# A gated cross-attention and FFN block: query products that read PSUM, keys of four tiles by one-hot matmuls, transfers in another order

**Profiler page.** One profiled execution on the slowest core, in us unless ns is written; L12 is line 12 of the kernel. 1 busy time (PEld: TensorE's weight loads), 2 busy tenths in 40 slices (PEclk: granted clock), 3 DMA queues, 4 the chain that ended last, 5 costly groups with the idle time before them and its releaser, 6 DMA issues.

```text
span 349.1 us, 5925 instructions
## 1 busy us (share of the span) xinstructions
PE 288.9 (83%) x1894; PEld 231.2 (66%) x1894; DVE 287.7 (82%) x503; ACT 221.0 (63%) x476; POOL 140.1 (40%) x97
## 2 busy tenths in 40 slices
PE   5940768879939969787969989899999989999993
PEld 4720547569829858687858889644444468888882
DVE  1216099979999999999999963889999879999993
ACT  1520265736664757741655454799889969999990
POOL 1054084695676855676654530022432500110000
PEclk9995699989987989998989999999999999999999
DMA  7259979998456463566273000011122100345535
GB/s 236 70 178 390 385 224 398 363 337 278 171 188 242 143 244 120 219 241 240 84 251 149 2 2 0 2 61 60 63 82 99 60 0 2 60 65 79 97 62 120
DMA packets 13044, 52.93 MB, mean 152 GB/s; under 512 B 1870, under 2 KB 4438, under 8 KB 8534
## 3 DMA queue, kind: packets, MB, share of 16 engines
q0 software_dynamic: 5616, 37.23, 33.1%
q1 hardware_dynamic: 5919, 14.67, 11.6%
q10 hardware_dynamic: 1487, 0.76, 0.7%
HBM read 41.64 MB, written 11.21 MB: 151 GB/s over the span
## 4 chain that ended last, share of the span: by engine, by line
PE 41%; DVE 38%; DMA 11%; issue 5%; POOL 2%; ACT 2%; ACTq 0%; DVEq 0%; SPq 0%; POOLq 0%
PE bank L1047 16%; PE bank L1014 15%; DVE prod L1120 15%; DVE bank L1126 7%; DMA xres<-in_x_dram 4%; DMA kv<-kv_rows,row 4%; PE bank L836 4%; DVE xres L1172 3%; PE bank L844 2%; DVE xmax L1178 2%; DMA ctx_ld<-in_ctx_dram 2%; DVE bn L1090 1%; DVE srec L1150 1%; DMA kv_rows<-kvrow 1%; PE bank L788 1%
## 5 line engine op out<-in xcount | busy, mean ns | idle before, releaser
L1120 DVE TENSOR_TENSOR prod<-kv,q 128x1024 f32<-128x1024 f32 x32 | 66.3, 2071 | 11.4 <-DMA kv<-kv_rows,row 11.4
L836 PE MATMUL bank<-ident,kv 128*128 128x128 f32 x512 | 67.6, 296 | 7.9 <-POOL kv L400 6.9
L836 PEld LDWEIGHTS bank<-ident,kv 128*128 128x128 f32 x512 | 66.0, 212 | 10.3 <-POOL kv L400 9.0
L400 POOL TENSOR_TENSOR kv<-kv,pr 128x2048 f32<-128x2048 f32 (+1 forms) x16 | 58.0, 3626 | 32.1 <-DVE pr L1156 32.0
L732 ACT ACTIVATE hidden<-bank,bin__58,zscale 128x512 f32 x64 | 49.3, 778 | 4.9 <-issue 1.2
L1014 PE MATMUL bank<-xhi,win 128*128 128x512 f16 x128 | 48.5, 379 | 0.3 <-DVE xhi L1353 0.3
L1014 PE MATMUL bank<-xlo,win 128*128 128x512 f16 x128 | 48.5, 379 | 0.1
L1427 DVE SCALAR_TENSOR_TENSOR hlo<-hq,rel_wout,hhi 128x512 f16<-128x512 int16 x64 | 45.7, 746 | 0.0
L389 POOL DMA_INDIRECT kv<-kv_rows,row x32 | 37.5, 1171 | 10.7 <-issue 6.5
L1371 DVE TENSOR_REDUCE hmax<-hidden (+1 forms) x31 | 36.8, 1215 | 5.5 <-ACT hidden L732 5.2
L450 ACT ACTIVATE oT<-bank 128x512 f32<-128x512 f32 x16 | 9.5, 594 | 47.3 <-PE bank L836 47.3
(11 more groups left out here) (150 smaller groups left out, 448.2 us busy)
## 6 DMA issues: line engine op xcount, KB each, us to landing
out_dram<-xres SPq DMA_DIRECT2D x7, 512.0 KB, 2.6
out_dram<-y POOLq DMA_DIRECT2D x7, 512.0 KB, 5.5
kv_rows<-kvrow SPq DMA_DIRECT2D x4, 768.0 KB, 5.4
xres<-in_x_dram SPq DMA_DIRECT2D x3, 1024.0 KB, 11.9
xres<-in_x_dram SPq DMA_DIRECT2D x2, 512.0 KB, 7.0
win_ld<-in_L_ffn_W_in_dram SPq DMA_DIRECT2D x1, 1024.0 KB, 8.4
wout_ld<-in_L_ffn_W_out_dram SPq DMA_DIRECT2D x1, 1024.0 KB, 7.2
wkv_ld<-in_L_xattn_Wkv_dram SPq DMA_DIRECT2D x1, 512.0 KB, 5.0
```

What stands on the lines that cost most here:

```text
L400: pool.tensor_tensor(v4, v4, pr[k][:, 0:nt].rearrange("p t o h -> p (t o) h").unsqueeze(3) .broadcast_to([P, nt * KW, H, HD]), ALU.mult).t ...
L836: mm = pe.matmul(dst[:, c * 2 * P + t * P:c * 2 * P + (t + 1) * P], kv[:, (2 * u + t) % NS, off, 1, c * P:(c + 1) * P], ident[:], start=(o ...
L1120: dve.tensor_tensor(prod[t][:], kv[:, n % NS, :, 0, :], q[k][:, t, :].unsqueeze(1).broadcast_to([P, KW, D]), ALU.mult).then_inc(s_prod, 1)
```

**Starting point.**

- runs: 349.58, 350.2, 357.11 us, median 350.2
- profiled execution: 350.9 us, of which the span is 349.1
- busy share of the span: PE 83%, PEld 66%, DVE 82%, ACT 63%, POOL 40%
- chain that ended last: PE 41%, DVE 38%, DMA 11%, issue 5%, POOL 2%, ACT 2%
- largest lines of that chain: L1047 16%, L1014 15% (FFN matmuls), L1120 15%, L1126 7% (query products and their sums)
- mean granted TensorE clock: 0.95

**Computes.**

```python
x = x + tanh(g_xattn) * xattn(layernorm(x), ctx, seg, Wq, Wkv, Wo)
x = x + tanh(g_ffn)   * ffn(layernorm(x), W_in, b_in, W_out, b_out)

# xattn
gather = seg_id[:, :, None] - arange(4)
gc     = clip(gather, 0, lkv - 1)
k_sel, v_sel = kh[b, :, gc], vh[b, :, gc]
scores = einsum('bhqd,bhqkd->bhqk', qh, k_sel) * HDIM ** -0.5
scores = where(gather < 0, finfo.min, scores)
out    = einsum('bhqk,bhqkd->bhqd', softmax(scores), v_sel) @ Wo.T
# ffn: weights rounded to 8 bits, x and hidden to 16 bits by their global largest value
hidden = gelu(x_sim @ W_in_sim + b_in)
out    = quantize_a16(hidden) @ W_out_sim + b_out
```

**Patch.** Five things are altered.

1. The scaled copy of the queries to SBUF falls away for pairs 2 to 15. The query product reads the queries from PSUM (`ps_qs`, two banks in turn) and the keys from SBUF. The scale 1/sigma moves into the exponential, which becomes two instructions per pair, one per tile; the softmax scale 0.25 goes into 1/sigma.
2. For the tiles 0 to 3 (pairs 0 and 1) the keys don't come from the fetch but from TensorE: VectorE compares the segment numbers, brought to PSUM by transposes, with a column of row numbers (`onehots`), and `gather_k(n)` multiplies the four one-hot matrices with `kvrow`, four fp32 matmuls of 128x256 per tile into the bank `ps_k`. The values of these tiles are still fetched. Their queries are copied to SBUF unscaled.
3. SP's transfers stand in another order, with other waits.
4. GpSimd fetches pair i+1 in step i behind the weighing of pair i-2, rather than pair i ahead of it; three pairs are fetched before the steps begin. The 1/sigma of batch 1 stands in step 5.
5. `LN2_ACT` holds ten pairs rather than four; the pieces of x's statistics are one per step in steps 2 to 13. `win_chunk` writes to another bank and no longer waits for the residual.

The core of the diff:

```diff
-        LN2_ACT = (3, 4, 10, 12)
+        LN2_ACT = (1, 2, 3, 4, 5, 7, 9, 10, 11, 12)
-        WITH_FIRST = {3: 2, 7: 3}
+        WITH_FIRST = {5: 2, 9: 3}
...
+            sp.dma_start(wo_ld[:], w_o.rearrange("(c p) d -> p c d", p=P)).then_inc(s_wo, 16)
...
+            sp.wait_ge(s_edges, 16 * NB)
+            sp.wait_ge(s_kvzero, 1)
             store_table(0)
-            sp.wait_ge(*fetched(0))
-            sp.dma_start(wo_ld[:], w_o.rearrange("(c p) d -> p c d", p=P)).then_inc(s_wo, 16)
             load_x(1)
-            sp.wait_ge(*fetched(3))
             store_table(1)
-            sp.dma_start(win_ld[:], w_in.rearrange("(c p) f -> p c f", p=P)).then_inc(s_win, 16)
+            sp.wait_ge(*fetched(5))
             load_x(2)
             store_table(2)
-            sp.wait_ge(*fetched(6))
+            sp.wait_ge(*fetched(7))
             sp.dma_start(wout_ld[:], w_out.rearrange("(c p) d -> p c d", p=P)).then_inc(s_wout, 16)
+            sp.wait_ge(*fetched(9))
+            sp.dma_start(win_ld[:], w_in.rearrange("(c p) f -> p c f", p=P)).then_inc(s_win, 16)
+            store_table(3)
+            sp.wait_ge(*fetched(11))
             load_x(3)
-            store_table(3)
...
-                if i < NP:
-                    fetch(i)
                 if 2 <= i < NP + 2:
                     weigh_pair(i - 2, k)
+                if i + 1 < NP:
+                    fetch(i + 1)
...
-            INV_AT = ((4, 1),)
+            INV_AT = ((5, 1),)
...
             def exp(u, k):
                 act.wait_ge(s_shift, u + 1)
-                act.activation(sc[k], sc[k], ACT.Exp, scale=SCALE).then_inc(s_exp, 1)
...
+                for t in range(2):
+                    n = 2 * u + t - b * TB
+                    ins = act.activation(sc[k][:, t], sc[k][:, t], ACT.Exp, scale=inv[:, n:n + 1])
+                ins.then_inc(s_exp, 1)
...
-                if on(0):
-                    evac_q(i, k)
...
-            FIRST1 = {2: 1, 3: 3, 4: 4, 5: 6, 6: 7, 7: 8, 9: 9, 10: 10, 11: 11}
-            SECOND1 = {2: 2, 4: 5, 11: 12}
+            FIRST1 = {i: i - 1 for i in range(2, 14)}
...
+            def gather_k(n):
+
+                if n:
+                    pe.wait_ge(s_prod, n)
+                else:
+                    pe.wait_ge(s_kvrow, 1)
+                if n % 2 == 0:
+                    pe.wait_ge(s_oh, n // 2 + 1)
+                for off in range(KW):
+                    mm = pe.matmul(ps_k[:, off * D:(off + 1) * D], onehot[:, off, n * P:(n + 1) * P], kvrow[0:U, 0, 0:D],
+                                   start=True, stop=True)
+                mm.then_inc(s_kp, 1)
...
             def win_chunk(i):
 
                 pe.wait_ge(s_win, 16)
-                pe.wait_ge(s_x1, i - 3)
                 f = WIN_AT[i]
+                pe.wait_ge(*((s_wmax, f) if f else (s_kvrow, NB)))
...
-                if first(u, 1):
+                if u in (1, 2):
                     pe.wait_ge(s_q, u)
-                project(ps_q, xT[k], wqT, s_qp)
+                elif u:
+                    pe.wait_ge(s_prod, 2 * u - 2)
+                project(ps_qs[k] if u >= 2 else ps_q, xT[k], wqT, s_qp)
...
-                dve.wait_ge(s_q, u + 1)
-                dve.wait_ge(*fetched(n))
-                dve.tensor_tensor(prod[t][:], kv[:, n % NS, :, 0, :],
-                                  q[k][:, t, :].unsqueeze(1).broadcast_to([P, KW, D]), ALU.mult).then_inc(s_prod, 1)
+                if u < 2:
+                    dve.wait_ge(s_q, u + 1)
+                    dve.wait_ge(s_kp, n + 1)
+                    keys, query = ps_k[:].rearrange("p (o d) -> p o d", o=KW), q[u][:, t, :]
+                else:
+                    dve.wait_ge(s_qp, u + 1)
+                    dve.wait_ge(*fetched(n))
+                    keys, query = kv[:, n % NS, :, 0, :], ps_qs[k][:, t * D:(t + 1) * D]
+                dve.tensor_tensor(prod[t][:], keys, query.unsqueeze(1).broadcast_to([P, KW, D]), ALU.mult).then_inc(s_prod, 1)
...
+            def onehots(u):
+                at = slice(u * 2 * P, (u + 1) * 2 * P)
+                dve.wait_ge(s_segp, 1)
+                dve.wait_ge(s_jo, 1)
+                for off in range(KW):
+                    ins = dve.tensor_scalar(onehot[:, off, at], seg_ps[:, at], jo[:, off:off + 1], None, ALU.is_equal)
+                ins.then_inc(s_oh, 1)
```

More of the change, by code:

```diff
@@ L142, in flamingo_kernel @@
         wkv_ld = pre_r.put("wkv_ld", [P, 2 * C, D], F32)
-        ctx_ld = pre_r.put("ctx_ld", [KR, NB, D], F32)
+        ctx_ld = pre_r.put("ctx_ld", [U, NB, D], F32)
         kvrow = pre_r.put("kvrow", [KR, NB, 2 * D], F32)
         wq_ld = pre_r.put("wq_ld", [P, C, D], F32)
+        onehot = pre_r.put("onehot", [U, KW, 4 * P], F32)
+        q = [pre_r.put(f"q{i}", [P, 2, D], F32) for i in range(2)]
         wo_ld = pre2_r.put("wo_ld", [P, C, D], F32)
@@ L157, in flamingo_kernel @@
         row = keep_r.put("row", [P, NT], I32)
+        jo = keep_r.put("jo", [U, KW], F32)
         kv_rows = [nc.dram_tensor(f"kv_rows{b}", (TS, KW * 2 * D), F32, kind="Internal").ap() for b in range(NB)]
@@ L420, in _ @@
             fetch(1)
+            fetch(2)
             for i in range(2, NP + 4):
@@ L788, in idle_work, with segments_out @@
                     pe.transpose(bank[:, r % w * P:(r % w + 1) * P], ident[:], ident[:])
+            def segments_out():
+                pe.wait_ge(s_segc, 1)
+                pe.wait_ge(s_ctxT, 2)
+                for n in range(4):
+                    mm = pe.transpose(seg_ps[:, n * P:(n + 1) * P], seg_c[:, n:n + 1].broadcast_to([P, U]), ident16[:])
+                mm.then_inc(s_segp, 1)
             pe.wait_ge(s_ident, 2)
@@ L1268, in _ @@
             mask_numbers()
+            onehots(0)
             stats1(0)
             first_kv_copy()
+            onehots(1)
             stats1(1)
+            var_eps1(0, slice(0, 4))
             stats1(2)
-            stats1(3)
             qk(0, 0, 0)
             qk_sum(0, 0, 0)
+            stats1(3)
+            var_eps1(1, slice(4, TB))
             qk(0, 0, 1)
```

136 lines of the change are left out of this document (73 added, 63 removed).

**Estimate beforehand.** VectorE was taken to bound the attention, without gaps from 75.0 to 202.7 us, its second product waiting for GpSimd. 350.9 - 28.8 - 14.4 + 3 = 310.7, so 311 us; range 303 to 326 (0.8).

**Outcome.** Change in run time: -11.1%.

The changed kernel takes 311.49 us in the median of four runs (308.67 to 312.99), where the kernel before took 350.01 beside it (349.58 to 357.11): a ratio of 0.889, with an interval of 0.880 to 0.899. The profiled execution of the changed kernel took 308.67 us, with a span of 306.9 and a mean granted clock of 0.992, and it is the shortest of its four. So it is some 3 us better than the median; the experiments come back to that. The medians in this text are of all runs of a kernel, while the ratios leave out the slow runs, those over 1.5% above the fastest of the same kernel.

A forecast was written before the change was run, and what follows sets the result against it.

The forecast's parts named there:

- The product: VectorE's query product with queries in PSUM: 1.33 us each, between a lower bound of 1.22 and an upper of 2.67.
- The mechanism: A product with both operands in SBUF waits until GpSimd's weighing ends; the second took 2.67 us against 1.22.
- The rival of a slower PSUM product: PSUM operand, broadcast along four keys, slows the product to 2.75 us rather than 1.33: 351 us and up; chance 0.02.
- the one that the product still waits: Product still waits for GpSimd: 9.9 to 10.1 us a pair, pair 15 at 175, total 326; chance 0.05.
- The start: Up to pair 0's probabilities: they come at 30 us in place of 44.6, a gain of 14.6.
- Up to pair 7: Pair 7's probabilities at 89 us (transfers 88, computing 89.5) in place of 117.8, a gain of 28.8.
- the rival in which transfers hold the start: Fetches in bursts or late batch 1 of x put pair 7 at 101, not 89: 323 us; chance 0.12.
- GpSimd's order at nothing: GpSimd's fetch a step earlier but behind the weighing: costed at nothing, as the tile has nearly two steps until its product.
- From pair 7 on: Pairs 7 to 15: 8.8 us a pair, 70.4 in place of 84.8, a gain of 14.4.
- the plain step: VectorE's step before small weight-level instructions: 9.1 us, or 8.3 where statistics go to ScalarE.
- the rival of ScalarE: ScalarE becomes the bound: 9.7 us a pair from pair 2 on, pair 15 at 171, total 322; chance 0.14.
- The allowance of 3 us: At the end, added for last value sums at the lower clock level (1.6) and imperfect meshing of four engines.

The follow-up runs named there:

- the first execution: Profiled execution of the changed kernel as first measured, nothing altered: 308.67 us, the shortest of its four runs.
- the three medians: The changed kernel, measured once and then twice more unaltered beside the follow-up kernels: 311.49, 312.24 and 314.68 us.

**Why the prediction was right, and where its steps were not.**

**The product.** The mechanism is shown from both sides: the operand's place alone makes it 2.16 us on average or 1.21. The term was mis-sized: the prediction drew 1.33 from short instructions, and 1.21 was measured, just under its lower bound of 1.22. By the Trainium skill (Perfetto Trace Analysis, section Optimizing Scalar/DVE Operations) VectorE's access takes about 60 ns on SBUF and 125 on PSUM; the runs here show no such difference at this shape, with 1.21 from PSUM beside 1.22 from SBUF in the earlier trace rows. The rival of a slower PSUM product falls. So does the one that the product still waits. The Trainium skill (SBUF — State Buffer, section Who interferes with whom) has it that a VectorE instruction with two SBUF inputs contends with a GpSimd instruction that reads SBUF, and one with at most one SBUF input, outside the two-port modes, does not. The kernels with the operand in SBUF and in PSUM agree, 2159 and 1211 ns.

**The start.** Predicted 30 for pair 0, measured 27.9, with three terms missed. The prediction kept the end of the first queries at 19.1 from before; they ended at 17.1, since TensorE's work ahead of them ran about 2 us earlier (the projection of the context at 11.32 in place of 13.39), which the sum left out. A gather of keys was put at 1.0 us, half of a query group; the trace has it as a group of eight like that one, 1.9 us. From the end of product 1's sum to the end of the probabilities it was 2.6 us, where the sum had 3.5. Batch 1 of x, taken to land at 25, was there before 23.67, where ScalarE read it without a wait.

**Up to pair 7.** Predicted 89, measured 90.7 in the first execution and 95 to 96 in the others. The prediction had transfers (88) and computing (89.5) within 1.5 us of each other and took both to be free of gaps. With DMA engines, TensorE and VectorE all above 95% busy, they are not: a product waits 3.3 to 4.5 us for the fetch of pair 2, and in most executions another later. That is a small form of the rival in which transfers hold the start. The gain here was 22 to 27 us, not 28.8.

**GpSimd's order at nothing.** The step failed, though the total hardly shows it. The new order gains some 2 us before pair 7 by one trace, as the fetch no longer stands behind a power that waits, and loses 3 us behind it, as the joint power now stands behind the fetch. The prediction named the power behind the two issues and asked only whether the tile had time; it did not ask who waits for the power.

**From pair 7 on.** Predicted 8.8 us a pair, measured 69.75 / 8 = 8.72. It came out so near because two misses cancel: the plain step is 8.23 to 8.89 (predicted 8.3 and 9.1), less than the 8.6 on average plus 0.2 for waits, and two steps of 9.9 stand for the wait that was not foreseen. That wait is what the rival of ScalarE names (VectorE idle before its softmax sums), but its cause is GpSimd's queue; ScalarE itself was busy 51.6 of 69.7 us, and took two pairs more without loss.

**The end.** The allowance of 3 us was wrong: 146.8 us behind pair 15 before and after. In the sum it paid by chance for the later pair 7, which is why the three medians, 311.5 to 314.7, lie at and a little above the forecast of 311.

**What to carry to other kernels.**

Where one instruction has two durations, look for what runs beside the long one, and test it by moving an operand: the wait may close a loop between two engines, and then nothing that is taken off beside the wait shows until the loop is opened. A gain at the very start is mostly kept to the end when every later stage is paced by steps, since the transfers, too, are issued by steps; when a part is undone to price it, look for what in the other streams stood behind it. In an in-order queue, ask of every instruction behind a moved one who waits for it, and put what another engine waits for ahead of what only feeds a later step.
